# Four diagonal key blocks of a causal chunk in three units instead of four

### Which function is being tuned?

```python
# x: (1, 2048, 128); 16 heads of width 8
xn = layernorm(x)
scores = einsum('bhsk,bhtk->bhst', Q, K) / sqrt(8)
scores = where(tril(2048 x 2048), scores, -inf)
attn = einsum('bhst,bhtk->bhsk', softmax(scores), V) ; s = attn_cat @ w_o.T
g = silu(sum over the 2 best of 8 experts: wte * ((silu(xn @ w1.T) * (xn @ w3.T)) @ w2.T))
out = x + s * g
```

### What does the change do?

The fourth diagonal block joins the second: its 128 columns fill the bank behind the second's 384, and one mask matmul of 256 columns writes the first and the last 128 columns of that bank. The third block's two heads stand side by side in one bank, again with one mask matmul for two squares. A chunk has three diagonal units of 1024, 1024 and 512 exponential columns per pair of heads. Tables that name units by number are renumbered. In the feed-forward stage the third weight's passes move behind the transpose of the next tile.

```diff
-UNITS = [(c, j) for c in range(NC) for j in range(TC * (c + 1))]
+UNITS = [(c, j) for c in range(NC) for j in range(TC * (c + 1) - 1)]
+def key_blocks(c, j):
+    if j < TC * c:
+        return [(j, 0, CW, 0)]
+    k = j - TC * c
+    part = [(j, k * P, CW - k * P, 0)]
+    return part + [(j + 2, (k + 2) * P, P, CW - P)] if k == 1 else part
+def side_by_side(c, j):
+    return j == TC * c + 2
+def last_unit(c, end):
+    return UNIT_AT[(c, min(TC * c + end // P - 1, TC * c + TC - 2))]
...
-FIRST_UNIT = 5
+FIRST_UNIT = 4
-    cost = [unit_columns(*u)[1] + 60 for u in UNITS] * NG
+    cost = [sum(w for _, _, w, _ in key_blocks(*u)) + 60 for u in UNITS] * NG
...
-SPREAD_AT = {20: [0], 28: [1], 33: [2]}
-PROJECT_AT = {27: [0], 32: [1], 36: [2]}
+SPREAD_AT = {18: [0], 25: [1], 29: [2]}
+PROJECT_AT = {24: [0], 28: [1], 32: [2]}
...
             def evacuate(g, c, first=0, end=CW, bank=psO):
-                act.wait_ge(o_mm, g * NU + UNIT_AT[(c, TC * c + end // P - 1)] + 1)
+                act.wait_ge(o_mm, g * NU + last_unit(c, end) + 1)
...
-                    nc.scalar.activation(probs[:, q % 2, 2 * p:2 * p + 2, 0:w], psS[:, 2 * p:2 * p + 2, 0:w],
+                    nc.scalar.activation(probs[:, q % 2, 2 * p:2 * p + heads, :], psS[:, 2 * p:2 * p + heads, :],
...
+            def two_blocks(bank, apart):
+                return bank.rearrange("p (b n) -> p b n", n=P)[:, 0::apart // P, :]
+            def hide(bank, apart):
+                return nc.tensor.matmul(two_blocks(bank, apart), identb[:, :],
+                                        behind[:, :].unsqueeze(1).to_broadcast([P, 2, P]), start=False, stop=True)
...
                 for h in (2 * p, 2 * p + 1):
-                    last = nc.tensor.matmul(psS[:, h, 0:w], K[b][0:SKM, j // TC, h, j % TC * P:(j % TC + 1) * P],
-                                            Q[b][0:SKM, c, h, first:CW], start=True, stop=j < TC * c)
-                    if j >= TC * c:
-                        last = nc.tensor.matmul(psS[:, h, 0:P], identb[:, :], behind[:, :], start=False, stop=True)
+                    bank, at = (psS[:, 2 * p, :], h % 2 * (CW // 2)) if side_by_side(c, j) else (psS[:, h, :], 0)
+                    for k, first, w, off in key_blocks(c, j):
+                        last = nc.tensor.matmul(bank[:, at + off:at + off + w],
+                                                K[b][0:SKM, k // TC, h, k % TC * P:(k % TC + 1) * P],
+                                                Q[b][0:SKM, c, h, first:CW], start=at + off == 0,
+                                                stop=j < TC * c)
+                    if j == TC * c:
+                        last = nc.tensor.matmul(bank[:, 0:P], identb[:, :], behind[:, :], start=False, stop=True)
+                    if j == TC * c + 1:
+                        last = hide(bank, CW - P)
+                if side_by_side(c, j):
+                    last = hide(psS[:, 2 * p, :], CW // 2)
                 last.then_inc(s_mm, 1)
...
-                for bank, lo, hi in parts:
-                    lo = max(lo, first)
-                    for h in range(HG if lo < hi else 0):
-                        last = nc.tensor.matmul(bank[32 * h:32 * h + VW, lo:hi], VA[:, j, h, :],
-                                                probs[:, q % 2, h, lo - first:hi - first],
+                for bank, low, hi in parts:
+                    for k, first, w, off in key_blocks(c, j):
+                        lo = max(low, first)
+                        for h in range(HG if lo < hi else 0):
+                            row = (2 * (h // 2), h % 2 * (CW // 2)) if side_by_side(c, j) else (h, off)
+                            last = nc.tensor.matmul(bank[32 * h:32 * h + VW, lo:hi], VA[:, k, h, :],
+                                                    probs[:, q % 2, row[0], row[1] + lo - first:row[1] + hi - first],
...
-            for w, done in ((0, self.u1_mm), (1, self.u3_mm)):
-                self.three_passes(psS[:, 2 * b + w, :], self.xT_high[:, b, :], self.xT_low[:, b, :], w, first
-                                  ).then_inc(done, 1)
+            self.three_passes(psS[:, 2 * b, :], self.xT_high[:, b, :], self.xT_low[:, b, :], 0, first
+                              ).then_inc(self.u1_mm, 1)
         if self.live(s, 0):
...
             nc.tensor.transpose(self.turned(psO), self.xg[:, s % 3, :], ident[:, :]).then_inc(self.t_mm, 1)
+        if self.live(s, 1):
+            self.three_passes(psS[:, 2 * b + 1, :], self.xT_high[:, b, :], self.xT_low[:, b, :], 1, first
+                              ).then_inc(self.u3_mm, 1)
```

More of the change, by code:

```diff
@@ L64, with exp_width, chunk_left @@
 NPAIR = 2 * NU
-def unit_columns(c, j):
-    first = P * max(0, j - TC * c)
-    return first, CW - first
+def key_blocks(c, j):
[6 more added lines that the diff above has]
+    return j == TC * c + 2
+def exp_width(c, j):
+    return 2 * (CW - 2 * P) if side_by_side(c, j) else CW
+def last_unit(c, end):
+    return UNIT_AT[(c, min(TC * c + end // P - 1, TC * c + TC - 2))]
+def chunk_left(c, j):
+    if c < NC - 1 or (j % TC != TC - 1 and j != TC * NC - 2):
+        return None
+    return j // TC
 def blocks(g, s):
@@ L171 @@
 NPC = len(PIECES)
-PIECE_UNIT = [UNIT_AT[(c, TC * c + end // P - 1)] for c, _, end in PIECES]
-SPREAD_AT = {20: [0], 28: [1], 33: [2]}
-PROJECT_AT = {27: [0], 32: [1], 36: [2]}
-GATE_AT = {9: 0, 10: 1, 11: 2, 12: 3}
+SPREAD_AT = {18: [0], 25: [1], 29: [2]}
+PROJECT_AT = {24: [0], 28: [1], 32: [2]}
+GATE_AT = {8: 0, 9: 1, 10: 2, 11: 3}
 def build(nc, x, wqkvT, woT, gateT, w1T, w3T, w2T, out):
@@ L392, in _ @@
                 if g + 2 < NG:
-                    if c == NC - 1 and j % TC == TC - 1:
+                    if chunk_left(c, j) is not None:
                         sp.wait_ge(s_mm, 2 * n + 2)
-                        load_k(g + 2, j // TC)
-                    if j == TC * c + TC - 1:
+                        load_k(g + 2, chunk_left(c, j))
+                    if j == TC * c + TC - 2:
                         sp.wait_ge(s_mm, 2 * n + 2)
@@ L485, in _ @@
                         cut_maxima(it[1], it[2] // TC)
-                if c == NC - 1 and j % TC == TC - 1 and g < NG - 1:
+                if chunk_left(c, j) is not None and g < NG - 1:
                     pool.wait_ge(o_mm, n + 1)
-                    place_v(g + 1, j // TC)
+                    place_v(g + 1, chunk_left(c, j))
                 if g == NG - 1 and (c, j) == (0, 0):
@@ L555, in exps @@
                     evacuate(g, NC - 1, 0, CW // 2, psM[:, 1, :])
-                first, w = unit_columns(c, j)
+                heads = 1 if side_by_side(c, j) else 2
                 for p in range(2):
@@ L763, in weigh @@
                 parts = ((psM[:, 1, :], 0, CW // 2), (psO, CW // 2, CW)) if halves else ((psO, 0, CW),)
-                for bank, lo, hi in parts:
-                    lo = max(lo, first)
-                    for h in range(HG if lo < hi else 0):
-                        last = nc.tensor.matmul(bank[32 * h:32 * h + VW, lo:hi], VA[:, j, h, :],
-                                                probs[:, q % 2, h, lo - first:hi - first],
-                                                start=(j == 0), stop=(j == TC * c + hi // P - 1))
+                for bank, low, hi in parts:
[5 more added lines that the diff above has]
+                                                    probs[:, q % 2, row[0], row[1] + lo - first:row[1] + hi - first],
+                                                    start=(j == 0), stop=(q == last_unit(c, hi) and lo == max(low, k % TC * P)))
                 last.then_inc(o_mm, 1)
```

### What does the profiler show before the change?

The page is one execution under the profiler, slowest core; times in us unless marked ns, Lnnn a source line. Parts: engine busy times, 40 slices in busy tenths (PEclk is TensorE's granted clock), DMA queues, the critical chain, the costliest instruction groups (busy, mean ns, idle before and its releaser), DMA issues.

```text
span 650.4 us, 10902 instructions
## 1 busy us (share of the span) xinstructions
PE 604.7 (93%) x3859; PEld 280.4 (43%) x3859; DVE 475.5 (73%) x1194; ACT 361.2 (56%) x503; POOL 140.7 (22%) x204
## 2 busy tenths in 40 slices
PE   4939968999999989999999999999999999999996
PEld 2702125777777773333333333234323234332343
DVE  7589957666655423888888788887788887876673
ACT  2410142344443447666667666766676766777763
POOL 5337796000000000342342100000010004420110
PEclk9765557999999999999999999999999999999998
DMA  8469510111111124201123001001000001102011
GB/s 242 147 191 312 187 44 13 34 43 37 38 41 34 41 55 136 77 24 57 38 68 105 31 10 37 21 34 57 17 19 3 19 1 33 42 0 57 1 34 32
DMA packets 38333, 39.22 MB, mean 60 GB/s; under 512 B 4314, under 2 KB 31130, under 8 KB 38090
## 3 DMA queue, kind: packets, MB, share of 16 engines
q1 hardware_dynamic: 29498, 27.78, 13.9%
q10 hardware_dynamic: 6736, 6.56, 3.3%
q0 software_dynamic: 2048, 4.20, 2.2%
HBM read 23.58 MB, written 14.84 MB: 59 GB/s over the span
## 4 chain that ended last, share of the span: by engine, by line
PE 80%; DVE 8%; POOL 4%; issue 3%; ACT 3%; DMA 1%; DVEq 0%; ACTq 0%; SPq 0%
PE psO L767 19%; PE psM L727 17%; PE psS L745 16%; PE psO L1154 7%; POOL slot_x L997 4%; PE psS L1111 4%; PE psS L1112 3%; PE psS L1113 3%; PE psM L1141 3%; DVE junk L642 3%; PE psS L748 2%; ACT probs L561 2%; DVE mpart L639 2%; PE psM L682 1%; PE psM L767 1%
## 5 line engine op out<-in xcount | busy, mean ns | idle before, releaser
L561 ACT ACTIVATE probs<-psS 128x1024 f32<-128x1024 f32 (+3 forms) x320 | 269.6, 896 | 121.1 <-PE psS L745 68.6
L639 DVE TENSOR_REDUCE mpart<-psM 128x1 f32<-128x512 f32 x384 | 244.9, 684 | 34.2 <-PE psM L727 32.9
L727 PE MATMUL psM<-K,Q 72*128 72x512 bf16 (+3 forms) x640 | 213.5, 377 | 17.0 <-DVE mpart L642 8.8
L745 PE MATMUL psS<-Q,K 75*128 75x512 bf16 (+3 forms) x640 | 173.2, 348 | 3.1 <-ACT probs L561 2.2
L767 PE MATMUL psO<-probs,VA 128*16 128x512 f32 (+3 forms) x1280 | 141.9, 515 | 0.0
L642 DVE CUSTOM_DVE_ANT_0 junk<-psM,causal 128x128 bf16<-128x128 f32 (+3 forms) x256 | 113.0, 487 | 34.0 <-PE psM L727 32.7
L727 PEld LDWEIGHTS psM<-K,Q 72*128 72x128 bf16 x640 | 56.0, 98 | 178.4 <-DVE mpart L639 82.6
L745 PEld LDWEIGHTS psS<-Q,K 75*128 75x128 bf16 x640 | 60.2, 98 | 59.6 <-ACT probs L561 17.5
L1195 ACT ACTIVATE probs<-psS 128x512 f32<-128x512 f32 x39 | 23.3, 597 | 73.9 <-PE psS L1113 73.9
L451 POOL CAST msplit<-mfull 128x16 bf16<-128x16 f32 x16 | 3.1, 196 | 278.2 <-DVE mfull L648 278.2
L1168 DVE TENSOR_TENSOR ff_xT_low<-psO,ff_xT 128x128 fp32r<-128x128 f32 x39 | 11.4, 291 | 57.8 <-ACT ff_xT L1199 57.8
(11 more groups left out here) (160 smaller groups left out, 518.9 us busy)
## 6 DMA issues: line engine op xcount, KB each, us to landing
K<-kparts SPq DMA_DIRECT2D x16, 288.0 KB
Q<-qparts SPq DMA_DIRECT2D x16, 288.0 KB
attn_raw<-xnT SPq DMA_DIRECT2D x12, 256.0 KB, 2.2
slot_x<-zeros SPq DMA_DIRECT2D x1, 2496.0 KB, 12.2
ff_xg<-slot_x SPq DMA_DIRECT2D x39, 64.0 KB, 1.9
slot_y<-ff_y SPq DMA_DIRECT2D x39, 64.0 KB, 1.5
W<-w1T ACTq DMA_DIRECT2D x1, 2048.0 KB, 17.3
W<-w3T ACTq DMA_DIRECT2D x1, 2048.0 KB, 12.4
```

Of the source, the lines that this page charges most:

```text
L561: nc.scalar.activation(probs[:, q % 2, 2 * p:2 * p + 2, 0:w], psS[:, 2 * p:2 * p + 2, 0:w], ACT.Exp, scale=SCALE).then_inc(s_exp, 1)
L639: nc.vector.tensor_reduce(out=mpart[:, h, i, c:c + 1], in_=bank, axis=AX.X, op=ALU.max).then_inc(m_red, 1)
L727: nc.tensor.matmul(bank[:, 0:w], Q[b][0:SK, i // TC, h, i % TC * P:(i % TC + 1) * P], K[b][0:SK, c, h, 0:w], start=True, stop=True).then_i ...
L745: last = nc.tensor.matmul(psS[:, h, 0:w], K[b][0:SKM, j // TC, h, j % TC * P:(j % TC + 1) * P], Q[b][0:SKM, c, h, first:CW], start=True, s ...
```

### How long did it take before?

| what | value |
|---|---|
| profiled execution, time and span | 652.15 us, 650.4 us |
| TensorE (PE) busy | 604.7 us (93%) |
| VectorE (DVE), ScalarE (ACT) busy | 475.5 us (73%), 361.2 us (56%) |
| 120 to 290 us (feed-forward and first units): PE, DVE, ACT busy | 164.66, 100.56, 84.48 of 170 us |
| 400 to 460 us (attention): PE, DVE, ACT busy | 59.92, 49.76, 41.47 of 60 us |
| 580 to 620 us (last group): PE, DVE, ACT busy | 37.65, 27.52, 30.17 of 40 us |
| granted TensorE clock from 120 to 640 us | 1.00 |
| exponentials, ACT mean of one: 1024, 768, 512, 256 columns | 1024, 811, 595, 381 ns |
| chain that ended last, shares | PE 80%, DVE 8%, POOL 4%, ACT 3% |

### What was predicted before the run?

TensorE was taken to set the pace through most of the attention, ScalarE and the hand-overs in the last group. Gains of 2.5 + 0.7 + 1 = 4.2 us gave 647.5 us, with a range of 642.5 to 652.

### Faster or slower?

The edit saved 1.4% of the run time.

The changed kernel takes 642.99 us as median of four executions (640.15 to 644.67) against 652.51 us for the kernel before on the same chip: a ratio of 0.9863 with a 95% interval of 0.9832 to 0.9894, some 9 us less. The four lie in two pairs: 640.15 and 641.78 us at a mean TensorE clock of 0.937 and 0.936, 644.20 and 644.67 us at 0.929.

The account below looks back on a forecast made before the run.

Parts of the forecast that it names:

- the 1 us allowed for it: Feed-forward stage: TensorE is idle some 5 of 170 us, and the earlier transpose may give back about 1 us.
- The fixed price of a unit: Attention, TensorE's stream: sixteen units fewer at 0.10 to 0.23 us each give 1.6 to 3.7 us, say 2.5.
- the masks would save next to nothing: Diagonal masks on TensorE: a 128-column mask adds 0.06 us, about its columns, so one twice as wide saves next to nothing.
- The last group's 0.7 us: Last group, paced by ScalarE and hand-overs: a diagonal of 6.84 us; with three units about 0.7 us less.
- use up the gain there: Very end: the last exponentials must wait for the evacuation behind the previous weighing, which uses up the gain there.
- The feared other side: Last group: TensorE waits some 1 us in each diagonal, 2 us more at the end, fixed price not saved: 655 us.

### Why the prediction held its range, and where its steps missed

The time of 642.99 us lies at the lower edge of the range of 642.5 to 652 us, and faster was the right side; but the point was 647.5 us, a gain of 4.2 us from the kernel's 651.69, and the gain measured beside the kernel before was 9.5 us in the medians, made up of other parts than those forecast. It had also given 0.71 to a time within 1% and 0.24 to faster by over 1%, and the ratio of 0.9863 is the second. That the median lies inside the range is in part luck: with the 8.4 us that the feed-forward stage gave in place of the 1 us allowed for it, the sum would have been 640.1 us, below the range, and two of the four executions, 640.15 and 641.78 us, are below it. The median is inside because the other two ran at a lower mean clock, in the traced one through a fall that the prediction did not have.

**The main cause is the order in the feed-forward stage**, for which the prediction had counted 1 us. With this reorder alone, and the diagonal units as they were, the kernel took 641.93 us against 651.86, and the attention began 8.4 us earlier (234.3 for 242.7 us). The way it works: the down projection of one tile writes the bank that also holds the transposed copy of a newer tile, and so waits until VectorE has taken that copy's low part (the remainder of the tile behind its rounded high part, made from the copy in that bank). In the kernel before the transpose came behind all six passes of the two up projections. The low part then ended too late for the weight load to be issued ahead. The timeline of one tile of the kernel before, three rows:

```profile
183.61 0.27 PE L1134 MATMUL psO<-ident,ff_xg 128*128 128x128 f32 x1
...
184.23 0.29 DVE L1168 TENSOR_TENSOR ff_xT_low<-psO,ff_xT 128x128 fp32r<-128x128 f32 x1 [1.29 <-ACT ff_xT L1199]
...
184.68 0.97 PEld L1154 LDWEIGHTS psO<-W,probs 128*128 128x128 f32 x8 [0.42 <-issue]
```

And of the changed kernel:

```profile
182.26 0.30 PE L1174 MATMUL psO<-ident,ff_xg 128*128 128x128 f32 x1
...
183.20 0.29 DVE L1211 TENSOR_TENSOR ff_xT_low<-psO,ff_xT 128x128 fp32r<-128x128 f32 x1 [1.09 <-ACT ff_xT L1242]
...
183.58 0.60 PE L751 MATMUL psM<-K,Q 72*128 72x512 bf16 x2
...
183.80 1.08 PEld L1197 LDWEIGHTS psO<-W,probs 128*128 128x128 f32 x8
```

Before, the load starts at 184.68 us, 0.16 us behind the low part's end at 184.52. After, the low part ends at 183.49, and the load starts at 183.80 while the two matmuls ahead of it, from 183.58 on, are still running. The chain of waits shows what that is worth a tile (start, us, what), the kernel before:

```profile
184.75 1.09 PE psO L1154 x8
```

The changed kernel:

```profile
184.18 0.89 PE psO L1197 x8
```

That is 0.20 us less for the down projection, of which the transpose, now ahead of the second up projection, takes some back: this tile's period is 3.40 for 3.56 us. In the last tiles, where TensorE has no maxima to make between, the down projection waits for the low part in both kernels (its load starts 0.16 us behind the low part's end in each), but the low part comes earlier and a tile takes 3.28 for 3.54 us. Over all 38 steps the mean went from 3.52 to 3.31 us, 8 us in sum. The opposite test shows the same wait: with TensorE's order of the change kept and the low part put behind VectorE's product, a tile took 3.90 us and the whole 660.25 us. The Trainium skill, "TensorE: Matmul & The Clock Gate", section "Step-by-step: what each phase is for", says that TensorE can take a weight load ahead of matmuls that are still under way; the 183.80 and 183.58 us of the changed kernel agree. The Trainium skill, "PSUM — Partial Sum Buffer", section "PSUM bank collisions raise a hardware error", says that two engines are to be kept off one bank at the same time, which is what the wait does; no run here shows such a collision.

**The step that failed** is the sentence that TensorE was idle only some 5 of 170 us in that stage, so that about 1 us could be had. The busy time of matmuls is modelled and laps over their neighbours: a stall of 0.2 us in each tile left the engine "busy", 60.00 of 60 us from 120 to 180 us in both kernels. It could be seen in the idle time of the weight loads ahead of the down projection, 19.3 us in 46 pieces, and in its 1.09 us in the chain.

**The fixed price of a unit** was right in kind and a little small in size. It was put at 0.10 to 0.23 us for each of 16 units that go, 2.5 us in all. The two blocks weighed together took 0.99 us where 0.77 and 0.34 were spent apart, 0.12 us less, and one slow matmul behind a weighing (0.32 instead of 0.22 us) went as well. From the first score to the end of the last group's first chunk, 13 diagonals, the change gained 3.9 us, 0.30 us each. That the masks would save next to nothing held: 0.11 us for 256 columns, 2 x 0.06 for two of 128. Where the remaining 0.08 us a diagonal come from was not separated.

**The last group's 0.7 us** were not gained. They had been counted on a shorter diagonal, three units of exponentials for four. With the packing alone and the clock at full speed the third chunk took 28.7 us as before; its diagonal was shorter (6.36 for 6.84 us), but the unit with the last item of the maxima gave that back (4.20 us for 3.67, from the start of one unit's exponentials to the start of the next's). Only the second chunk gained, 0.3 us. The fourth chunk grew by 0.4 us. There ScalarE now stands idle until the first half's evacuation (the copy of the weighed values out of their bank) can start, and the last exponentials come behind it:

```profile
631.88 0.38 ACT L571 ACTIVATE xnT<-psM 128x256 f32<-128x256 f32 x1 [1.62 <-PE psO L808]
632.16 1.08 ACT L585 ACTIVATE probs<-psS 128x512 f32<-128x512 f32 x2
```

The prediction had expected this wait to use up the gain there; that it is what cost the 0.4 us is read from these rows and was not tested. The feared other side, 1 us lost in each diagonal of the last group and 2 us at the end, did not come. And in the profiled execution of the changed kernel the third chunk took 33.3 us, since TensorE's clock fell to 0.50 for about 10 us. The prediction had no such term.

**So the packing's 4 us do not show in the median.** The reorder alone has a ratio of 0.9828 to the kernel before, the whole change 0.9863, and their intervals (0.9806 to 0.9851, 0.9832 to 0.9894) overlap. With the packing alone the ratio was 0.9974 (0.9934 to 1.0014): six executions of ten took 646.25 to 648.84 us and four 653.04 to 655.43 us, at mean clocks of 0.938 or more and 0.931 or less. With the whole change and the last item of the maxima one unit later, no execution of four was below a mean clock of 0.941, and the kernel took 638.97 us, 0.9783 of the kernel before.

**What stays open** is why the mean clock was low in some executions with the packing and in none without it. No execution of the kernel before (13 in the second comparison) had a mean clock under 0.935, none of four with the reorder alone under 0.938; with the packing and the last item in its old place (the whole change, the packing alone, and the whole change with the low part late), 6 of 16 were at 0.931 or less. One of those six was traced. The fall there came about 1.8 us behind the end of a wait of 1.6 us on GpSimd's last part of the maxima, but the packing alone had the same wait of 1.6 us in its trace and stayed at 1.00, and the kernel before had one of 1.3 us. The wait can't be the whole cause.

### What carries over to other kernels?

Where two engines share a bank, look at who must let go of it before TensorE may write again, and issue the work that frees it first: here three passes changing places with one transpose were worth 8.4 us, more than the 4 us of the whole packing of the diagonals. Read a stall of TensorE from the weight loads' idle time, over all the lines that it can move to, and from the length of a line's pieces in the chain of waits, not from the matmuls' busy time. A gain of 4 us in one stage was lost in the traced execution to a fall of TensorE's clock in the next, so compare the granted clock of every execution, not of the profiled one alone.

### What the hardware did that was not expected

TensorE's clock fell from 1.00 to 0.50 in a stage where TensorE had been busy 9.63 of 10 us, then 3.40 of 5 us with one wait of 1.6 us in them, and stayed down while it was busy all of the time (6.00 of 6 us); it was back at 586 to 590 us (0.96). The third chunk took 4.6 us more than in the kernel before and in the packing alone, whose clock stayed at 1.00. The Trainium skill, "Advanced Engine Details and Errata", section "Clock Domains", says that the array is gated to 1.2 GHz when idle and throttled by the power limiter. The level agrees with the 0.50 of the trace, while the same 1.6 us of waiting left the clock at 1.00 in the traced execution of the packing alone; which of the two it was, no run here shows.

Weighing two blocks in one run of 16 instructions took 0.99 us, as much as one full block of the same 512 columns (0.98 us). So a fixed part of 0.13 us, an estimate from the 0.98 us of 512 columns and the 0.34 us of 128, was paid once for both.
